# Sorted expert rows without a ring of buffers, an earlier row count, and block-diagonal values in self-attention

## The diff under test

Self-attention: the values are made with `sw_vg`, a 128x128 block-diagonal arrangement of the value weights for each of the four groups, so that TensorE writes the block-diagonal operand itself, into the bank that holds the turned tile. One ScalarE copy of 128x256 takes the turned tile and the values of the tile before it. The choice of experts is made by a function of ten operations, first for the sorted half and, after the row numbers, for the dense half. The row-number step stands behind the unit with `u == 20`. The 23 weight slices are all loaded into memory that is free by then, the rows come in six transfers into places of their own, and the results have places of their own, so that no load waits for a scatter.

```diff
+        sw_vg = sb("sw_vg", [P, NG, NG * HD])
...
-        xt = sb("xt", [P, 4, P])
+        XV = sb("XV", [P, 4, 2, P])
+        xt = XV[:, :, 0, :]
         KB = sb("KB", [P, 4, BT, NG, SQ])
-        VB = sb("VB", [P, 4, BT, NG, HD])
...
-        NLD = 6
-        XSL = sb("XSL", [P, NLD, ROW])
-        WST = OT[:, 0:NLD * F].rearrange("p (t f) -> p t f", t=NLD)
-        free_n = xn[:, :, :, :].rearrange("p a w c -> p (a w) c")
-        XST, YST = free_n[:, 0:3, :], free_n[:, 3:7, :]
+        XSL = sb("XSL", [P, SLOTS - SORTED, ROW])
+        GROUPS = [0, 1, 4, 8, 12, 16, SLOTS]
+
+        def row(t):
+            return PAY[:, t, :] if t < SORTED else XSL[:, t - SORTED, :]
+
+        def group_of(t):
+            return sum(t >= g for g in GROUPS[1:])
+
+        def expert_w1(t):
+            return OT[:, t * F:(t + 1) * F] if t < T // F else \
+                KB[:, :, :, :, :].rearrange("p k b g q -> p (k b g q)")[:, (t - T // F) * F:(t - T // F + 1) * F]
+
+        def row_out(t):
+            return QD[:, t // 4, t % 4, :, :].rearrange("p h q -> p (h q)") if t < 16 else \
+                SX[:, t // 4 - 4, 4 * (t % 4):4 * (t % 4) + 4, :].rearrange("p n k -> p (n k)")
+
+        XST = xn[:, 0, 0:3, :]
...
-            def load_rows(t):
-                if t >= NLD:
-                    sp.wait_ge(st_row[t % 4], 16 * ((t - NLD) // 4 + 1))
-                sp.dma_start(XSL[:, t % NLD, :], rows_in[t * P:(t + 1) * P, :]).then_inc(ld_row[t % NLD], 16)
-
-            def load_weights(t):
-                if t >= NLD:
-                    sp.wait_ge(s_h, t - NLD + 1)
-                sp.dma_start(WST[:, t % NLD, :], W1[bass.ds(own[t], 1), :, :].rearrange("a c f -> c (a f)"))\
-                    .then_inc(ld_row[t % NLD], 16)
-
             sp.wait_ge(s_own, 1)
             own = [sp.value_load(OWN[0:1, t:t + 1], min_val=0, max_val=E - 1) for t in range(SLOTS)]
-            sp.wait_ge(f_late, 4 * (NLD * F // 512))
-            for t in range(NLD):
-                load_weights(t)
+
+            sp.wait_ge(f_late, 4 * (E + E // 2))
+            for t in range(SLOTS):
+                sp.dma_start(expert_w1(t), W1[bass.ds(own[t], 1), :, :].rearrange("a c f -> c (a f)")).then_inc(ld_w, 16)
             sp.wait_ge(sent, 16 * SORTED)
-            for t in range(NLD):
-                load_rows(t)
-            for g in range(LATE - 1):
+            for k, (a, z) in enumerate(zip(GROUPS, GROUPS[1:])):
+                dst = PAY[:, a:z, :] if a < SORTED else XSL[:, a - SORTED:z - SORTED, :]
+                sp.dma_start(dst, rows_in[a * P:z * P, :].rearrange("(k p) c -> p k c", p=P)).then_inc(ld_row[k], 16)
+            for g in range(LATE):
                 sp.wait_ge(f_late, (g + 1) * (4 * E))
                 store(g)
-            for t in range(NLD, SLOTS):
-                load_weights(t)
-                load_rows(t)
-                if t == 2 * NLD:
-                    sp.wait_ge(f_late, LATE * (4 * E))
-                    store(LATE - 1)
             sp.wait_ge(st_out, 16 * LATE)
-            for k in range(4):
-                sp.wait_ge(st_row[k], 16 * ((SLOTS - k + 3) // 4))
+            sp.wait_ge(st_row, 16 * SLOTS)
...
-            def evac_xt(t, j):
-                act.wait_ge(a_tr, t + 1)
-                wait_reuse(act, a_v, t - 3)
-                nc.scalar.activation(xt[:, j, :], psum[0][:, 0:P], ACT.Copy).then_inc(a_xt, 1)
+            def evac_xv(t, j):
+
+                if static(t) and t == 0:
+                    act.wait_ge(a_tr, 1)
+                else:
+                    act.wait_ge(a_v, t)
+                wait_reuse(act, a_o, t - 4)
+                parts = slice(0, 1) if static(t) and t == 0 else slice(0, 2)
+                nc.scalar.activation(XV[:, j, parts, :],
+                                     psum[0][:, 0:2 * P].rearrange("p (a c) -> p a c", a=2)[:, parts, :], ACT.Copy)\
+                    .then_inc(a_xt, 1)
+
+            def evac_last_values(t, j):
+                if static(t) and t == NT - 1:
+                    act.wait_ge(a_v, NT)
+                    act.wait_ge(a_o, NT - 4)
+                    nc.scalar.activation(XV[:, NT % 4, 1, :], psum[0][:, P:2 * P], ACT.Copy).then_inc(a_xt, 1)
...
-            def own_values(t, j):
-                act.wait_ge(a_v, t + 1)
-                wait_reuse(act, a_o, t - 3)
-                for g in range(NG):
-                    rows = slice(g * 32, g * 32 + 32)
-                    last = nc.scalar.activation(VB[rows, j, :, g, :],
-                                                psum[1][rows, 0:P].rearrange("p (b k d) -> p b k d", b=BT, k=NG)
-                                                [:, :, g, :], ACT.Copy)
-                last.then_inc(a_vb, 1)
...
-            pipeline(act, [(5, evac_probs), (2, own_keys), (0, evac_xt), (3, exp_scores), (5, evac_o), (1, own_values),
+            pipeline(act, [(5, evac_probs), (2, own_keys), (0, evac_xv), (1, evac_last_values), (3, exp_scores), (5, evac_o),
                            (-1, centre)], NT, 4, 6)
...
-                pool.wait_ge(ld_row[t % NLD], 32 * (t // NLD + 1))
+                pool.wait_ge(ld_row[group_of(t)], 16)
                 pool.wait_ge(s_f, t + 1)
                 nc.gpsimd.indirect_dma_start(
                     out.rearrange("b s d -> (b s) d"),
-                    bass.IndirectOffsetOnAxis(XSL[:, t % NLD, ROW - 1:ROW].bitcast(I32), 0),
-                    YST[:, t % 4, :], None, bounds_check=T - 1, oob_is_err=False).then_inc(st_row[t % 4], 16)
+                    bass.IndirectOffsetOnAxis(row(t)[:, ROW - 1:ROW].bitcast(I32), 0),
+                    row_out(t), None, bounds_check=T - 1, oob_is_err=False).then_inc(st_row, 16)
...
             def self_values(t, j):
 
-                wait_reuse(pe, a_vb, t)
+                wait_reuse(pe, a_xt, t + 1)
                 for b in range(BT):
-                    for g in range(4):
-                        last = mm(psum[1][32 * g:32 * g + 32, 32 * b:32 * b + 32],
-                                  xt[:, j, b * SQ:(b + 1) * SQ], sw_v[:, :])
+                    for g in range(NG):
+                        last = mm(psum[0][32 * g:32 * g + 32, P + 32 * b:P + 32 * b + 32],
+                                  xt[:, j, b * SQ:(b + 1) * SQ], sw_vg[:, g, :])
                 last.then_inc(a_v, 1)
 
...
             def weigh_values(t, j):
                 pe.wait_ge(a_sp, t + 1)
-                pe.wait_ge(a_vb, t + 1)
+                pe.wait_ge(a_xt, t + 2)
                 wait_reuse(pe, a_x2, t)
                 for b in range(BT):
                     for g in range(4):
                         last = mm(psum[7][32 * g:32 * g + 32, b * SQ:(b + 1) * SQ],
-                                  VB[:, j, b, :, :].rearrange("p h d -> p (h d)"),
+                                  XV[:, (j + 1) % 4, 1, b * SQ:(b + 1) * SQ],
                                   SP[:, j, b, g * SQ:(g + 1) * SQ])
                 last.then_inc(a_o, 1)
 
...
-                if u == 24:
+                if u == 20:
                     router_step(steps)
...
             def turn_rows(t):
-                pe.wait_ge(ld_row[t % NLD], 32 * (t // NLD + 1))
+                pe.wait_ge(ld_row[group_of(t)], 16)
                 if t < 2:
                     pe.wait_ge(s_slot, 1)
                 wait_reuse(pe, s_xt, t - 1)
-                tr(psum[6 + t % 2][:, 0:P], XSL[:, t % NLD, 0:P]).then_inc(s_t, 1)
+                tr(psum[6 + t % 2][:, 0:P], row(t)[:, 0:P]).then_inc(s_t, 1)
 
             def hidden_rows(t):
                 pe.wait_ge(s_xt, t + 1)
                 if t < 4:
+                    pe.wait_ge(ld_w, 16 * SLOTS)
                     pe.wait_ge(f_g, LATE * E * FC)
                 wait_reuse(pe, s_g, t - 3)
                 for j in range(FC):
                     last = mm(psum[t % 4][:, j * P:(j + 1) * P],
-                              WST[:, t % NLD, j * P:(j + 1) * P], XST[:, t % 3, :])
+                              expert_w1(t)[:, j * P:(j + 1) * P], XST[:, t % 3, :])
                 last.then_inc(s_h, 1)
...
+            for g in range(NG):
+                V.tensor_copy(sw_vg[:, g, g * HD:(g + 1) * HD], sw_v[:, g * HD:(g + 1) * HD])
...
-            link(V.tensor_tensor(KEY[:, :, :], PRB[:, :, :], SEL[:, :, :], ALU.mult))
-            link(V.tensor_scalar(RT[:, :, :], SEL[:, :, :], -1.0, None, ALU.add))
-            link(V.tensor_tensor(KEY[:, :, :], KEY[:, :, :], RT[:, :, :], ALU.add))
-            link(V.tensor_reduce(any_[:, :], KEY[:, :, :], AX_X, ALU.max))
-            link(V.tensor_scalar(rmx[:, :], any_[:, :], 0.0, None, ALU.is_lt))
-            link(V.tensor_scalar(any_[:, :], any_[:, :], 0.0, None, ALU.is_ge))
-
-            link(V.tensor_tensor(KEY[:, :, :], KEY[:, :, :], over_experts(any_[:, :]), ALU.mult))
-            link(V.tensor_tensor(RT[:, :, :], PRB[:, :, :], over_experts(rmx[:, :]), ALU.mult))
-            link(V.tensor_tensor(KEY[:, :, :], KEY[:, :, :], RT[:, :, :], ALU.add))
```

(61 more changed lines are left out.)

## The computation

```python
x = x + cross_attention(layernorm(x), ctx, mask)            # 16 heads of 8
# self-attention: 16 query heads, 4 key and value heads of 8
v = (h @ w_v).reshape(B, S, 4, 8)                           # w_v is 128 x 32
k, v = repeat(k, 4), repeat(v, 4)
x = x + softmax(rope(q) @ rope(k).T / sqrt(8)) @ v @ w_o
# experts: each expert marks its top T/8 tokens by probability; a token goes to the
# likeliest expert that marked it, or to its likeliest expert if none did
probs = softmax(xt @ Wg)
masked = where(sel, probs.T, -inf)
tok2exp = where(sel.any(0), argmax(masked, 0), argmax(probs.T, 0))
x = x + probs[tok2exp] * (gelu(xt @ W1[tok2exp]) @ W2[tok2exp])
```

## The kernel as it stood

| what | number |
|---|---|
| busy over the span: TensorE, VectorE, ScalarE, GpSimd | 84%, 72%, 63%, 43% |
| self-attention, 560 to 580 us: TensorE, VectorE, ScalarE, GpSimd | 18.54, 15.94, 19.18, 13.78 us |
| granted TensorE clock there | 1.00 |
| sorted rows, 820 to 840 us: TensorE, VectorE, ScalarE, GpSimd | 10.50, 5.90, 4.49, 8.08 us |
| granted TensorE clock there | 0.76 |
| copies of values into `VB` (L702), 128 | 23.5 us busy, 184 ns each |
| copy of the turned tile `xt` (L680), 128x128 | 277 ns |
| ScalarE activation of 128x256 in cross-attention (L611) | 483 ns |
| matmul with `wqk`, 128x128 moving, 256 of them | 35.2 us busy |
| matmul of values with `sw_v`, 128x32 moving, 1,024 of them | 15.7 us busy, 201 ns each |
| indirect write of a tile of rows by GpSimd (L933) | 982 ns each |

### One profiled run, no edit

How to read it: one execution, slowest core, us unless ns; L and a number is a source line. 1 busy time by engine, 2 the same in 40 slices (tenths; PEclk the granted TensorE clock), 3 DMA queues, 4 the chain that set the end, 5 groups by cost and what they waited for, 6 DMA issues and landing times.

```text
span 871.5 us, 28358 instructions
## 1 busy us (share of the span) xinstructions
PE 735.8 (84%) x9332; PEld 595.1 (68%) x9332; DVE 629.8 (72%) x1489; ACT 544.8 (63%) x1773; POOL 373.9 (43%) x373
## 2 busy tenths in 40 slices
PE   4474999999999999999995759999969999993554
PEld 2253677777777777777774648888859988893554
DVE  5444899999999999999996667887766444368411
ACT  2352777778787877777782469999953544451221
POOL 1340564555554544554432957676643000033333
PEclk9886999999999999999999889999975999997786
DMA  6567444444444444444300200000000000015241
GB/s 154 87 137 159 79 86 87 96 93 92 86 90 91 90 87 93 89 87 88 62 1 20 80 1 3 3 1 0 2 3 1 1 1 1 2 44 163 83 130 56
DMA packets 186733, 55.09 MB, mean 63 GB/s; under 512 B 147228, under 2 KB 185376, under 8 KB 186674
## 3 DMA queue, kind: packets, MB, share of 16 engines
q1 hardware_dynamic: 183872, 50.74, 27.9%
q0 software_dynamic: 1504, 3.17, 1.1%
q10 hardware_dynamic: 1298, 0.40, 0.2%
HBM read 46.95 MB, written 7.77 MB: 63 GB/s over the span
## 4 chain that ended last, share of the span: by engine, by line
PE 44%; ACT 14%; SPq 13%; issue 12%; DVE 7%; POOL 4%; DMA 4%; ACTq 1%; POOLq 0%; DVEq 0%
PE energy L448 20%; PE bank L448 14%; PE bank L451 11%; SPq L479 8%; ACT PR L611 6%; ACT KB L713 3%; DVE STAT L1419 2%; SPq L485 2%; POOL rows_in L933 2%; DMA XSL<-rows_in 1%; ACT xn L674 1%; ACT VB L702 1%; DMA out<-xn,XSL 1%; POOL SX L871 1%; ACT xt L680 1%
## 5 line engine op out<-in xcount | busy, mean ns | idle before, releaser
L611 ACT ACTIVATE PR<-energy,STAT 128x256 f32<-128x256 f32 x512 | 234.4, 483 | 108.2 <-DVE STAT L1419 108.2
L1419 DVE TENSOR_REDUCE STAT<-energy 128x512 f32 (+1 forms) x256 | 164.1, 684 | 26.4 <-PE energy L448 26.1
L451 PE MATMUL bank<-ident,PR 128*128 128x128 f32 x1024 | 152.0, 282 | 22.6 <-DVE PT L1436 18.6
L1436 DVE COPY PT<-bank 128x512 f32<-128x512 f32 x256 | 161.6, 670 | 0.8 <-PE bank L451 0.6
L451 PEld LDWEIGHTS bank<-ident,PR 128*128 128x128 f32 x1024 | 109.1, 141 | 53.6 <-issue 41.1
L797 POOL TENSOR_TENSOR QB<-QT,headmask 128x512 f32<-128x512 f32 x32 | 33.3, 1039 | 195.0 <-DMA MK<-in_mask_BxSxS_ik 132.3
L611 ACT ACTIVATION_READ_ACCUMULATOR PR<-energy,STAT (+1 forms) x512 | 110.6, 216 | 0.0
L804 POOL TENSOR_SCALAR MZ<-MK 128x512 bf16<-128x512 int32 x64 | 94.1, 1488 | 0.0
L448 PEld LDWEIGHTS bank<-wv_s,CT 128*128 128x128 f32 x512 | 67.9, 194 | 32.6 <-issue 32.0
L448 PE MATMUL bank<-CT,wk_s 128*128 128x512 f32 x128 | 67.4, 609 | 6.1 <-DVE CT L1443 6.1
L448 PE MATMUL bank<-PT,VT 128*32 128x128 f32 x2048 | 69.2, 276 | 0.0
(11 more groups left out here) (243 smaller groups left out, 1427.0 us busy)
## 6 DMA issues: line engine op xcount, KB each, us to landing
CX<-in_ctx SPq DMA_DIRECT2D x512, 32.0 KB, 2.6
MK<-in_mask_BxSxS_ik SPq DMA_DIRECT2D x128, 128.0 KB
rows_in<-fill SPq DMA_DIRECT2D x1, 2967.0 KB, 19.4
XSL<-rows_in SPq DMA_DIRECT2D x23, 129.0 KB, 2.4
OT<-in_L_ffn_W SPq DMA_DIRECT2D x23, 128.0 KB, 2.4
X<-in_x SPq DMA_DIRECT2D x4, 512.0 KB, 7.6
VLT<-v_last SPq DMA_DIRECT2D x4, 512.0 KB, 9.3
w_s<-in_L_ffn_W SPq DMA_DIRECT2D x1, 1024.0 KB, 5.9
```

The source lines that it names most:

```text
L451: return nc.tensor.transpose(o, i, ident[0:n, 0:n])
L611: nc.scalar.activation(PR[:, b, g, :], EB[:, g, e * KEYS:(e + 1) * KEYS], ACT.Exp, bias=STAT[:, bass.ds(t, 1), b, 1, g:g + 1].rearrange("p ...
L1419: V.tensor_reduce(STAT[:, bass.ds(t, 1), b:b + 2, 1, g:g + 1].rearrange("p a b g -> p (a b g)"), EB[:, g, :].rearrange("p (e k) -> p e k", ...
L1436: V.tensor_copy(PT[:, k % 2, e, 2 * half:2 * half + 2, :].rearrange("p g k -> p (g k)"), psum[1 if e else 7]).then_inc(ev_t, 1)
```

## Timing with the edit

Faster: a run takes 4.3% less time than it did.

The changed kernel takes 835.57 us (median of four runs, 834.06 to 838.12) against 872.87 us (871.37 to 875.78) for the kernel before in the same comparison: a ratio of 0.9572, 95% interval 0.9536 to 0.9607. It is 37.3 us faster (the difference of the medians). The prediction was 861 us with a range of 851 to 870; the direction was right, and the time lies well outside the range.

A forecast was written before the change was run, and what follows sets the result against it. The prediction took TensorE to replace ScalarE as self-attention's limit (+10 us), and the tail to lose the ring's wait, each tile then costing the larger of TensorE's passes and GpSimd's scatter (-21 us). Sum -11 us: 861 us, range 851 to 870.

The forecast's parts named there:

- The sorted rows: Tail: without the ring's wait for scatters and reloads, the end comes at 851 us against 871.5, or -21 us.
- the 1.55 us per tile: Sorted rows: cost taken per tile without the ring's wait; after the first result, 22 more in 34 us.
- The 8.2 us at the end: Tail: time from the last row result, read as 862.83 us, to the end, taken over unchanged.
- The step on self-attention: Self-attention: value matmuls with 128 moving columns go from 0.49 to 1.08 us, TensorE becomes the limit, about +10 us.
- The sum for TensorE: Self-attention: TensorE's need per tile, 4.08 - 0.29 + 0.59 = 4.38 us.
- The start of the sorted rows: Tail: TensorE's 14.27 us pause is its 23 register loads and stays; earlier row numbers do not move the start.
- The stated way to a slower kernel: Combined copy waits for values, 4.9 us per tile (+26); row tiles at half clock save only 11; 887 us; slower 0.07.

## Looking back

### Why the prediction was right in direction and wrong in size

The medians moved by 37.3 us and the forecast was 11 us. About 18 us of the gap are self-attention, which was forecast as a loss of 10 us and gained 8; 8 us are the sorted rows, forecast at 21 and measured at 29. The direction was right because of the sorted rows alone.

**What made the kernel faster: the waits for scatters, 28 us.** Before, the sorted rows used a ring of six places for rows and four for results, and a place was loaded anew only when a scatter had landed. With those waits put back into the changed kernel (and its six row loads cut into 23 single tiles for it), and all separate places and early weight loads kept, it took 863.46 us instead of 835.57, and the sorted rows took 67.0 us to the end, as before the change, instead of 38.1. Cutting the six row loads into 23 without any wait left 835.11 us. So neither the number of loads nor the places are the cause, but the round of load, work and scatter: 10.5 to 11.8 us for about four tiles, with 2.27 us for the scatter to land and 2.10 for the load in the round of 11.75. TensorE waited five times for such loads, 23.4 us in all (24.4 us in the kernel before), while VectorE, which writes the results, never waited for a scatter. The Trainium skill, page "DMA: Bandwidth & Descriptors", section "Anatomy of one DMA — SWDGE (gpsimd) path", puts a fixed cost of about 2.0 us on each transfer that GpSimd issues, most of it for the confirmation that the last byte has landed; the scatter's 2.27 us agrees with it.

**The sorted rows had the right mechanism and a size that was off.** The prediction said that the ring's waits go and that a tile then costs the larger of TensorE's passes (1.4 us at full clock, 2 us at half) and GpSimd's scatter (1 us and its issue). It took 1.55 us per tile: 4 us to the first result, 34 us for 22 more, 8.2 us from the last result to the end. Measured are 3.9, 23.6 (799.27 to 822.82) and 10.7 us. The term that was mis-sized is the 1.55 us per tile. TensorE's results came every 1.07 us on average, and between 800 and 820 us it was busy for 19.77 of 20 us at a granted clock of 1.00 (2.4 GHz). The scatter is the larger cost after all: one every 1.29 us from the first to the last, which sets the end. The trace of the kernel before already had the price of TensorE's passes at both clocks. Here are row tiles soon after a wait for a load, others later in a batch of rows, and the windows around them (TensorE's busy time first, the granted clock third from the end):

```profile
818.75 0.42 PE L451 MATMUL bank<-ident,XSL 128*128 128x128 f32 x1
...
820.67 0.42 PE L451 MATMUL bank<-ident,XSL 128*128 128x128 f32 x1
```

```profile
809.47 0.27 PE L451 MATMUL bank<-ident,XSL 128*128 128x128 f32 x1
...
810.47 0.27 PE L451 MATMUL bank<-ident,XSL 128*128 128x128 f32 x1
```

```profile
809.20:811.60 2.40, 2.40 (x22) 2.24 (x21) 2.40 (x10) 1.70 (x5) 1.55 (x2) 1.00 0.11 32
817.00:822.00 5.00, 5.00 (x25) 5.00 (x25) 2.48 (x10) 1.61 (x6) 1.05 (x1) 0.50 0.60 170
```

A tile takes 1.92 us at a clock of 0.50 and 1.00 us at 1.00, not 1.4. Each wait for a load thus cost more than its length: the granted clock was 0.67 to 0.84 between 800 and 860 us in the kernel before, and 0.78 from 820 to 840 us in the changed kernel with the waits put back. The 8.2 us at the end were misread too: 862.83 us was taken as the last row result, but two more follow, the last at 865.47, 6.0 us ahead of the end.

**The step on self-attention failed.** The prediction had TensorE's block of value matmuls go from 0.49 to 1.08 us and TensorE become the limit at 4.38 us per tile, +10 us. The block still takes 0.49 us: the new weights have 32 columns for each group, and `NG * HD` in the diff says so. With this part alone the kernel took 862.34 us instead of 872.89 us, and the stage 132.6 us instead of 140.6. ScalarE lost four copies of 184 ns per tile (0.74 us, put at 0.77 in the prediction) and got one that is 0.11 us longer, and the time between tiles fell from 4.08 to 3.70 us. The gain is less than the 0.63 us that ScalarE saves, since ScalarE is no longer the limit: it waits about 0.5 us for TensorE in each tile. TensorE is busy for 19.53 of 20 us and VectorE for 18.05. So the limit did move off ScalarE, as forecast, but at 3.70 us per tile and not at 4.38; which of the other engines sets the 3.70 us was not separated. From the sixth tile on (27 copies of the turned tile from 527.13 to 633.07 us before, from 527.84 to 624.14 after) that is 9.6 us less; the stage as a whole gained 8.1, since its first tiles take 1.5 us longer than before.

**The sum for TensorE was too high as well.** It took TensorE's need as the time between tiles less the idle time shown, 3.79 us, before it added the wider matmuls. With 128 moving columns in place, TensorE was busy without a gap and took 4.09 us per tile; less the 0.61 us between the two blocks, its need without them is about 3.48 us, an estimate. Even the wide operand would have made self-attention only 3.4 us longer than before the change (143.95 us, from 507.65 to 651.60 in that run, against 140.57), not 10, and its tiles stand 4.09 us apart against 4.08. On the block itself, the page "TensorE: Matmul & The Clock Gate" of the Trainium skill, section "Step-by-step: what each phase is for", says that a matmul's throughput goes by the columns of the moving operand, one per cycle. Here four times the columns made the block only 2.2 times as long (1.10 against 0.49 us); for such small matmuls the measurement decides.

**The start of the sorted rows: right that the registers hold it, but the early row numbers are needed.** The prediction said that TensorE's pause of 14.3 us ahead of the sorted rows is made of its 23 register loads of expert numbers and would stay, and that earlier row numbers don't move the start. It did stay (14.41 us), and without those loads it was 5.15 us and the kernel took 826.91 us; so at least 9.3 us of it are the loads. But the prediction left out that the new order needs the earlier row numbers. With them behind the 25th dense unit again, the 23 weight loads that now stand ahead of the row loads made the rows land late, TensorE waited 17.65 us and then another 2.02 us for them, and the kernel took 839.19 us. They protect the gain; they don't add to it. The choice of experts in two parts has no run of its own; the stretch of router and dense units that holds it went from 139.26 to 138.84 us.

**The stated way to a slower kernel** was that the combined copy has to wait for values and each tile takes 4.9 us, and that the row tiles stay at half clock. The copy does wait, 0.47 and 0.49 us in the timeline, but ScalarE has the time for it since its four copies are gone; and the row tiles had the full clock from 800 us on.

### What to carry to other kernels

A ring whose places wait for a transfer out and then for a transfer in costs a whole round per few tiles, here 10.5 to 11.8 us, and lowers the granted clock of the engine that starves (here 0.50 right behind a wait, against 1.00 from 800 to 820 us in the changed kernel); where memory that is free by then can hold everything, the waits can go, and the next limit here was the engine that issues the scatters, at 1.29 us each. Before pricing a matmul, write down its moving columns from the tensor's declaration, and take an engine's need per tile from a stretch in which it never waits, not from the period less its idle time. A chain of waits shows only the steps on it: look for the last result of a stage in the engine's own timeline. When loads are moved ahead of others on one queue, check what must now be ready earlier: that is where a seemingly idle reordering earns its place.

### What the runs showed of the hardware that was not expected

- Reading 23 numbers from SBUF into TensorE's registers holds it for at least 9.3 us (the pause fell from 14.41 to 5.15 us without them), 0.40 us each; if the whole pause is theirs, 0.63 us each. The profile shows the time only as "issue".
- A block of 32 records (16 float32 matmuls) with stationary operands of 128x32 takes 0.49 us with 32 moving columns and 1.10 us with 128, both at a granted clock of 1.00.
- Right behind a wait of 5.14 us for a load, TensorE's row tiles stand 1.92 us apart at a granted clock of 0.50 (half of 2.4 GHz); later in a batch of rows, with TensorE busy throughout, they stand 1.00 us apart at 1.00.
- GpSimd's indirect writes of 128 rows follow each other every 1.29 us, 0.98 us busy and 0.30 us between; the median from the start of one to its landing is 2.2 us.
- TensorE's busy time within a stage that another engine limits can overstate its need: 18.5 of 20 us at 4.07 us per tile would be 3.77 us, but the run with TensorE as the limit gives about 3.48 us, an estimate (4.09 less 0.61).
